# Turning a self attention's heads to rows with VectorE's block transpose, and moving work at the ends of layers

## The edit

The self attention loses the pieces back0 and back1. VectorE reads the banks of V0 and V1 itself, turns 32x32 blocks, inverts the sums and divides; the scatter has four transfers (one for each 32 partitions) in place of two, the regrouping four in place of one, and the residual comes at i == 8 in place of 3. In the other three attentions the store of the heads is issued by ScalarE's queue. The last batch's normalisation is VectorE's in the first, the cross and the shared attention and in the last feed-forward. In the first attention half of the rates' loads go to ScalarE's queue, the rates are turned after the first pieces, ScalarE copies the first two xT, and the turning for the next layer is split over two steps.

```diff
-    "self": ((("V1", -1), ("k", 4)), (("back0", -1), ("back1", -1), ("q", 4)), (("V0", 0), ("xT", 5)), (("v", 1),)),
+    "self": ((("V1", -1), ("k", 4)), (("q", 4),), (("V0", 0), ("xT", 5)), (("v", 1),)),
...
         def scatter(u):
-            wait(sp, scattered, 32 * u)
+            wait(sp, scattered, 64 * u)
+            sp.wait_ge(divided, u + 1)
+            for j in range(4):
+                sp.dma_start(by_head[u, j].rearrange("q (b i) d -> i (q b) d", i=32), heads[32 * j:32 * j + 32, :, :]).then_inc(scattered, 16)
...
+        def turn_values(u, half):
+            name = f"V{half}"
             dve.wait_ge(made[name], u + 1)
+            wait(dve, divided, u)
+            blocks_of = slice(half * 2 * (S // 32), (half + 1) * 2 * (S // 32))
+            nc.vector.transpose(heads_b[:, blocks_of, :], bank(name, u)[:, :].rearrange("p (b i) -> p b i", i=32)).then_inc(moved[name], 1)
+
+        def normalise(u):
...
+            nc.vector.reciprocal(row_sum[:, :], heads_b[:, :, DH]).then_inc(summed, 1)
+            dve.wait_ge(summed, u + 1)
+            nc.vector.tensor_tensor(heads[:, :, :], heads_b[:, :, 0:DH], row_sum[:, :].unsqueeze(2).broadcast_to([P, QUADS * (S // 32), DH]),
+                                    ALU.mult).then_inc(divided, 1)
...
-                if own and i == 7 and in_range(n - 1):
-                    normalise(n - 1, 0)
-                    normalise(n - 1, 1)
+                if own and i == 5 and in_range(n - 1):
+                    turn_values(n - 1, 1)
+                    normalise(n - 1)
+                if own and i == 12 and in_range(n):
+                    turn_values(n, 0)
...
+        def save_heads(u):
+            wait(act, heads_saved, 16 * u)
+            act.wait_ge(moved["V0"], u + 1)
+            act.wait_ge(moved["V1"], u + 1)
+            nc.scalar.dma_start(heads_dram[u].rearrange("q p s -> p q s"), heads_t[:, u % 2, :, :]).then_inc(heads_saved, 16)
...
+        def norm_last():
+            u = B - 1
...
+            for t in range(NT):
+                nc.vector.tensor_scalar(x_rows(u)[:, t, :], z[:, u % 2, t, :], mean_var[:, u % 2, t, 0:1], rstd[:, t:t + 1],
+                                        ALU.subtract, ALU.mult).then_inc(normed, 1)
...
-            for a, name in enumerate(("w_q", "w_k", "b_q", "b_k")):
+            for a, name in ((0, "w_q"), (2, "b_q")):
...
+            for a, name in ((1, "w_k"), (3, "b_k")):
+                for c in range(2):
+                    nc.scalar.dma_start(rate_rows[QUADS * a:QUADS * a + QUADS, :, c, :], weights[name].rearrange("(q j) d -> q j d", j=4)).then_inc(rates_in, 16)
...
-                if n == B:
-                    for job in range(2 * EARLY):
+                if n in (B, B + 1):
+                    for job in range(EARLY * (n - B), EARLY * (n - B + 1)):
                         turn_next(job)
```

More of the change, by code:

```diff
@@ L272, in attention @@
         qk_t = sb("qk_t", [P, 2, 2 * DT, S])
-        by_head = nc.dram_tensor("by_head", [B, H, S, DH], F32, kind="Internal").ap()
-        regrouped = sb("regrouped", [P, 3, NT, D])
+        by_head = nc.dram_tensor("by_head", [B, 4, QUADS, S, DH], F32, kind="Internal").ap()
+        regrouped = sb("regrouped", [P, 2, NT, D])
         b_qk = sb("b_qk", [P, 2 * DT])
         b_v = sb("b_v", [P, D])
-        row_sum = sb("row_sum", [P, NT, H])
-        heads = sb("heads", [P, NT, D])
+        heads_b = sb("heads_b", [P, QUADS * (S // 32), 32])
+        row_sum = sb("row_sum", [P, QUADS * (S // 32)])
+        heads = sb("heads", [P, QUADS * (S // 32), DH])
     else:
@@ L307, in attention @@
     recip_saved, dense_in, heads_ready = sem("recip_saved"), sem("dense_in"), sem("heads_ready")
-    v_ready, summed = sem("v_ready"), sem("summed")
+    v_ready, summed, divided = sem("v_ready"), sem("summed"), sem("divided")
     z_done, stats_done, moments_done = sem("z_done"), sem("stats_done"), sem("moments_done")
@@ L399, in read_max @@
             sp.dma_start(rows[DH:P:32, u % 4, 0, :, :], max_dram[u].rearrange("(q j) s -> j q s", j=4)).then_inc(max_in, 16)
[L401 to L405, removed]
         def read_sums(u):
@@ L427, in scatter, with regroup @@
         def scatter(u):
-            wait(sp, scattered, 32 * u)
-            for t in range(NT):
[L430 to L438, removed]
+            wait(sp, scattered, 64 * u)
+            sp.wait_ge(divided, u + 1)
+            for j in range(4):
+                sp.dma_start(by_head[u, j].rearrange("q (b i) d -> i (q b) d", i=32), heads[32 * j:32 * j + 32, :, :]).then_inc(scattered, 16)
+        def regroup(u):
+            sp.wait_ge(scattered, 64 * (u + 1))
+            wait(sp, z_done, u - 1)
+            wait(sp, gathered, 64 * u)
+            for t in range(NT):
+                for half in range(2):
+                    sp.dma_start(regrouped[64 * half:64 * half + 64, u % 2, t, :],
+                                 by_head[u, :, 2 * t + half].rearrange("j (r i) d -> j r (i d)", i=16)).then_inc(gathered, 16)
         if cross:
@@ L455, in sync @@
                 read_max(n + 1)
-            if project and in_range(n - 1):
-                save_heads(n - 1)
             if cross and has_piece(kind, "cT", n + 4):
@@ L574, in piece @@
                 mm = values(g, u, int(name[1]))
[L575 to L579, removed]
             if name == "out":
@@ L608, in move_values @@
         def move_values(u, half):
[L609 to L612, removed]
+            wait(act, heads_saved, 16 * (u - 1))
             name = f"V{half}"
-            if earlier is not None and u < 2:
-                act.wait_ge(earlier.made["back1"], B)
             act.wait_ge(made[name], u + 1)
             nc.scalar.activation(heads_t[:, u % 2, 2 * half:2 * half + 2, :], bank(name, u)[:, :], ACT.Copy).then_inc(moved[name], 1)
+        def save_heads(u):
[3 more added lines that the diff above has]
+            nc.scalar.dma_start(heads_dram[u].rearrange("q p s -> p q s"), heads_t[:, u % 2, :, :]).then_inc(heads_saved, 16)
         def move_turned(name, u):
@@ L669, in scalar @@
                     exp(n, h)
-                if h == 3 and in_range(n - 1):
+                if h == 3 and project and in_range(n - 1):
                     move_values(n - 1, 1)
+                    save_heads(n - 1)
                 if h == 3 and own and in_range(n + 4):
@@ L675, in scalar @@
                     move_qk("q", n + 4)
-                if h == 11 and in_range(n):
+                if h == 11 and project and in_range(n):
                     move_values(n, 0)
@@ L701, in norm @@
             nc.gpsimd.tensor_tensor(rstd[:, :], var_eps[:, :], consts["minus_half"][:, 0:NT], ALU.pow).then_inc(rstd_ready, 1)
+            if project and u == B - 1:
+                return
             pool.wait_ge(rstd_ready, 2 * u + 2)
@@ L758, in invert @@
             nc.vector.reciprocal(recips[:, u % 2, :], sums[:, u % 2, :]).then_inc(recip_done, 1)
-        def normalise(u, t):
-            name = f"back{t}"
+        def turn_values(u, half):
+            name = f"V{half}"
             dve.wait_ge(made[name], u + 1)
[L763 to L768, removed]
+            wait(dve, divided, u)
+            blocks_of = slice(half * 2 * (S // 32), (half + 1) * 2 * (S // 32))
+            nc.vector.transpose(heads_b[:, blocks_of, :], bank(name, u)[:, :].rearrange("p (b i) -> p b i", i=32)).then_inc(moved[name], 1)
+        def normalise(u):
+            dve.wait_ge(moved["V0"], u + 1)
+            dve.wait_ge(moved["V1"], u + 1)
+            wait(dve, scattered, 64 * u)
+            nc.vector.reciprocal(row_sum[:, :], heads_b[:, :, DH]).then_inc(summed, 1)
+            dve.wait_ge(summed, u + 1)
+            nc.vector.tensor_tensor(heads[:, :, :], heads_b[:, :, 0:DH], row_sum[:, :].unsqueeze(2).broadcast_to([P, QUADS * (S // 32), DH]),
+                                    ALU.mult).then_inc(divided, 1)
         def residual(u):
@@ L774, in residual @@
             if own:
-                dve.wait_ge(gathered, 16 * (u + 1))
-                nc.vector.tensor_tensor(z[:, u % 2, :, :], regrouped[:, u % 3, :, :], x_rows(u), ALU.add).then_inc(z_done, 1)
+                dve.wait_ge(gathered, 64 * (u + 1))
+                nc.vector.tensor_tensor(z[:, u % 2, :, :], regrouped[:, u % 2, :, :], x_rows(u), ALU.add).then_inc(z_done, 1)
             else:
@@ L795, in statistics @@
                 nc.vector.bn_aggr(mean_var[:, u % 2, t, :], stats[:, t, :]).then_inc(moments_done, 1)
+        def norm_last():
+            u = B - 1
+            dve.wait_ge(rstd_ready, 2 * u + 2)
+            dve.wait_ge(normed, NT * u)
+            for t in range(NT):
+                nc.vector.tensor_scalar(x_rows(u)[:, t, :], z[:, u % 2, t, :], mean_var[:, u % 2, t, 0:1], rstd[:, t:t + 1],
+                                        ALU.subtract, ALU.mult).then_inc(normed, 1)
         def take_v(u):
@@ L826, in vector @@
                     statistics(n - 3)
-                if own and i == 7 and in_range(n - 1):
```

(52 more changed lines are left out.)

## What the kernel has to compute

```python
x = _layernorm(x + _L0_attn_ref(x, ...))        # causal attention on sin and cos of phases
x = _layernorm(x + _L0_xattn_ref(x, ctx, ctx))  # cross attention
x = _layernorm(x + _L0_ffn_ref(x, ...))         # gated feed-forward with fake quantisation
x = _layernorm(x + _L1_attn_ref(x, W_qkv, b_qkv))   # self attention
x = _layernorm(x + _L1_xattn_ref(x, ctx, ...))      # cross attention, keys and values shared by the heads
x = _layernorm(x + _L1_ffn_ref(x, ...))         # ternary feed-forward

def _L1_attn_ref(x, W_qkv, b_qkv):
    qkv = (x @ W_qkv + b_qkv).reshape(B, D, 3, H, p).transpose(2, 0, 3, 1, 4)
    q, k, v = (qkv[0], qkv[1], qkv[2])
    scores = jax.nn.softmax(jnp.einsum('bhip,bhjp->bhij', q, k), axis=-1)
    out = jnp.einsum('bhij,bhjp->bhip', scores, v)
    return out.reshape(B, D, N)          # heads are not brought back beside the tokens
```

## Where the time went without the edit

| | us |
|---|---|
| median of 3 runs | 1822.33 (1817.48 to 1830.67) |
| profiled execution, its own time | 1813.33 |
| span of its trace | 1811.5 |
| TensorE matmuls busy | 1574.3 (87%) |
| VectorE busy | 1178.8 (65%) |
| ScalarE busy | 1058.8 (58%) |
| GpSimd busy | 514.1 (28%) |

### Its profile

The page is one execution under the profiler, slowest core; times in us unless marked ns, Lnnn a source line. Parts: engine busy times, 40 slices in busy tenths (PEclk is TensorE's granted clock), DMA queues, the critical chain, the costliest instruction groups (busy, mean ns, idle before and its releaser), DMA issues. The chain is left out here.

```text
span 1811.5 us, 38465 instructions
## 1 busy us (share of the span) xinstructions
PE 1574.3 (87%) x14916; PEld 1057.5 (58%) x14926; DVE 1178.8 (65%) x2122; ACT 1058.8 (58%) x1630; POOL 514.1 (28%) x589
## 2 busy tenths in 40 slices
PE   5999988999997699996896999999999999944775
PEld 4777666566654344432785666666666666622554
DVE  7866745577763244989552766768576777526995
ACT  4888740566555144989221566666545666616995
POOL 2255453033344300000121001112120222255995
PEclk9999996799889699998898999999879999977888
DMA  3233337566642000122003454544544555221001
GB/s 117 91 92 102 106 109 157 109 155 139 146 94 90 13 0 16 77 105 81 1 1 68 78 92 90 84 80 88 110 106 117 146 140 137 87 64 40 30 30 36
DMA packets 240626, 155.04 MB, mean 86 GB/s; under 512 B 114752, under 2 KB 235968, under 8 KB 240448
## 3 DMA queue, kind: packets, MB, share of 16 engines
q1 hardware_dynamic: 240448, 152.58, 34.1%
HBM read 84.90 MB, written 67.63 MB: 84 GB/s over the span
## 5 line engine op out<-in xcount | busy, mean ns | idle before, releaser
L606 ACT ACTIVATE self_probs<-self_bank 128x512 f32<-128x512 f32 x512 | 268.7, 600 | 99.6 <-PE self_bank L508 97.7
L747 DVE TENSOR_REDUCE self_neg_max<-self_bank 128x2 f32<-128x512 f32 x256 | 158.9, 683 | 100.9 <-PE self_bank L516 100.7
L747 DVE TENSOR_REDUCE shared_neg_max<-self_bank 128x2 f32<-128x512 f32 x256 | 160.0, 681 | 76.1 <-PE self_bank L516 76.0
L747 DVE TENSOR_REDUCE cross_neg_max<-cross_bank 128x2 f32<-128x512 f32 x256 | 160.5, 682 | 67.3 <-PE cross_bank L516 66.7
L606 ACT ACTIVATE cross_probs<-cross_bank 128x512 f32<-128x512 f32 x256 | 134.3, 599 | 59.6 <-PE cross_bank L508 59.6
L516 PE MATMUL cross_bank<-cross_rows 16*128 16x256 f32 x1024 | 150.1, 461 | 4.7 <-DMA cross_rows<-turned 4.7
L508 PE MATMUL cross_bank<-cross_rows 17*128 17x256 f32 x1024 | 141.3, 426 | 12.0 <-ACT cross_probs L606 6.3
L516 PE MATMUL self_bank<-self_rows 16*128 16x256 f32 x1024 | 133.1, 403 | 4.9 <-DMA self_rows<-self_rows_turned 4.8
L516 PE MATMUL self_bank<-shared_k_rows,shared_rows 16*128 16x256 f32 x1024 | 135.1, 422 | 0.5 <-ACT self_probs L606 0.5
L508 PE MATMUL self_bank<-shared_rows,shared_k_rows 17*128 17x256 f32 x1024 | 130.4, 403 | 5.8 <-ACT self_probs L606 2.1
L508 PE MATMUL self_bank<-self_rows 17*128 17x256 f32 x1024 | 131.3, 396 | 3.9 <-DMA self_rows<-self_rows_turned 1.5
(11 more groups left out here) (255 smaller groups left out, 3594.0 us busy)
## 6 DMA issues: line engine op xcount, KB each, us to landing
phase_heads<-phase_heads_t SPq DMA_DIRECT2D x16, 512.0 KB, 2.9
cross_rows<-turned SPq DMA_DIRECT2D x64, 128.0 KB, 4.5
cross_heads<-cross_heads_t SPq DMA_DIRECT2D x16, 512.0 KB, 4.7
self_rows_turned<-self_qk_t SPq DMA_DIRECT2D x16, 512.0 KB, 3.2
self_rows<-self_rows_turned SPq DMA_DIRECT2D x64, 128.0 KB, 4.2
shared_heads<-self_heads_t SPq DMA_DIRECT2D x16, 512.0 KB, 3.0
turned<-cross_xc_t SPq DMA_DIRECT2D x12, 512.0 KB, 5.7
x_all<-in__x_dram SPq DMA_DIRECT2D x16, 256.0 KB, 3.9
```

What stands on the lines that cost most here:

```text
L606: nc.scalar.activation(probs[:, half, h % 8, :], bank("scores", n * H + h)[:, :], ACT.Exp, scale=exp_scale).then_inc(exp_done, 1)
L747: nc.vector.tensor_reduce(neg_max[:, u % 2, plain_head(i), :], bank("plain", u * H + i)[:, :].rearrange("p (t s) -> p t s", t=NT), AXX, AL ...
```

## On the chip

Run time went up by 6.5%.

The changed kernel takes 1936.02 us (1922.94 to 1950.38, four runs), against 1821.05 us before (four runs): a ratio of 1.0649, with a 95% interval of 1.0594 to 1.0704. It was forecast to be faster, at 1794 us.

What follows compares the result with a forecast made beforehand. TensorE was taken to be the limit in the self attention. Gains of 14 + 12 + 1.7 + 2.6 = 30 us, less 2 us for ScalarE's stores, took 1822 us to 1794 us, range 1775 to 1811.

Steps and rivals of the forecast that it cites:

- VectorE has an idle third, so 1.4 us more a batch fit: Self attention: VectorE, busy 33.41 of 50 us, can take the block transpositions, 702 ns each, 1.4 us more a batch.
- 3.5 us off the 17.5 us: Self attention: in-order VectorE frees no banks of maxima while turning blocks, so only 14 of 17.5 us are credited.
- TensorE is the limit, so 14 of its 17.5 us come back: Self attention: turning back the heads costs TensorE 17.5 us, about 1.1 us a batch; its removal gains 14 us.
- ScalarE loses copies, but it wasn't the limit: Self attention: ScalarE loses its copies, but it wasn't the limit; no gain was credited for this.
- Layer ends and beginning give 12 + 1.7 + 2.6 us: Ends of three attention layers gain 4 us each, 12 in all; the very end 1.7; split loads at the beginning 2.6.
- The 2 us taken off for ScalarE's stores: First attention: ScalarE, nearly full there, must now issue stores, which costs 2 us of the gain.
- The way to slower: VectorE's longer blocks starve TensorE, its clock falls, 1850 us: Self attention: a third, some 90 us of work, at half speed adds 45 us, about 1850 us; chance of slower 0.05.

## Review

### Why the prediction was wrong

**The main cause.** TensorE's results go through eight banks, handed out in a ring. The change put VectorE's turn of a bank of values (V0 or V1, probabilities times values) behind maxima that need TensorE's next pair of heads, two of them for V1 and one for V0, while the ring gives that bank out again to the pair after that. TensorE therefore stood still twice in nearly every batch, 1.9 us on average (52.4 us in 27 waits), and its granted clock fell to 0.70 to 0.86 in the 50 us windows from 1000 to 1400 us, where before it had been 1.00 until 1300. With the turn moved ahead of those maxima, and nothing else, the kernel took 1811.3 us instead of 1936.0, level with the kernel before (1.0012, 0.9984 to 1.0041), and the waits fell to 3.5 us. The kernel before, with nothing changed but ScalarE's copies of those banks moved behind the next pair's work, was 5.05% slower. So it is the place of the release, not the engine or its load.

**VectorE has an idle third, so 1.4 us more a batch fit.** They did fit: the transposition took 708 ns against 702 forecast, and with the turn sooner VectorE was busy 38.66 us of 50 with TensorE at the full clock. But the share of busy time was the wrong question. The prediction saw that VectorE works in order, asked only whether the banks of the maxima would come free late, and took 3.5 us off the 17.5 us that TensorE saves. This is the step that failed: the bank that came late was the values' own, and in place of 3.5 us the runs showed 52.4 us of waits and a fallen clock, together 118 us between the first and the last scores of the self attention. The order of jobs in the ring and the place in VectorE's loop, both in the program, would have shown that V1's bank is due at the second pair of heads behind V1, and that VectorE reads it only after the maxima of the first. The Trainium skill, in "PSUM — Partial Sum Buffer", section "Engine vs sequencer instructions", calls the queues of ScalarE, VectorE and GpSimd strict FIFO. The trace agrees: VectorE idles 3.17 us with a complete bank at hand, because a maximum stands first in its program.

**TensorE is the limit, so 14 of its 17.5 us come back.** Not even with the turn in its better place. With the self attention's heads as before and the rest of the change, the kernel took 1803.8 us; with VectorE's turn, sooner, 1811.3 us. From the end of one batch's maxima to the next, a step took 19.4 us with the heads as before and 18.8 to 19.2 us with VectorE's turn in most steps, so 0.2 to 0.6 us of the 1.1 us came back; TensorE was no longer full (48.88 us busy of 50, against 49.98). The last steps and the passage to the shared attention gave it away again (the last two steps took 17.7 and 20.0 us against 17.9 and 16.3). In that passage TensorE began the first scores of the shared attention with a pause of 7.21 us, against 2.58 us; the queue's eight issues a batch for scatter and regrouping, in place of three, stand ahead of the shared attention's maxima there. That these issues are the cause was not tried.

**ScalarE loses copies, but it wasn't the limit.** In the self attention this held: it was busy 31.16 us of 50 before. For the stores that it gained elsewhere see below.

**Layer ends and beginning give 12 + 1.7 + 2.6 us.** The sum held, its terms roughly: the three attentions gave some 3 us each in place of 4, the very end and the beginning more than was said. From the last scores or values to the next stage's first memset the first attention took 33.0 us instead of 36.0, the cross attention 32.2 instead of 35.4, the shared attention 27.4 instead of 30.3; the last feed-forward took 3.3 us less, and the first scores came 3.7 us sooner. That is 16.1 us against 16.3. The cross attention as a whole took 20.7 us less in the changed kernel's trace (303.7 against 324.4), but most of that isn't the change's: with all of the change but VectorE's turn it took 322.2 us, and with the code of before 317.2 us in another trace.

But all of it together, without VectorE's turn, made only 7 us (0.9964, 0.9930 to 0.9998). The 2 us taken off for ScalarE's stores were too few. From the first to the last scores the first attention took 222.2 us in that kernel and 224.2 us in the changed one, against 218.1 before, so it gave back the gain of the beginning. In the shared attention nothing had been taken off. There the store stands between two of ScalarE's copies, the later copy frees its bank later, TensorE waits 0.36 us for it in most batches (4.6 us in all), and a step takes 17.5 us instead of 17.0. It is the main cause over again, in small. That the stores alone do this, in either stage, wasn't tried.

**The way to slower: VectorE's longer blocks starve TensorE, its clock falls, 1850 us.** Half of this is what happened, at a chance of 0.05 for any slowing and at too small a price: VectorE did starve TensorE, and the clock fell. But it wasn't the length of the blocks, as the same blocks one pair sooner cost nothing of the kind. The price was also added up wrong, as 90 us of work at half speed take 90 us more and not 45. Measured, the clock cost some 69 us and the waits 45 us more: idle transpositions on TensorE ahead of the same waits brought the clock back to 1.00 and the time to 1852.5 us, with VectorE's turn where the change had put it.

### What to carry to other kernels

When the reader of a shared bank changes, write down when the ring gives that bank out again and which of the reader's earlier instructions depend on work that TensorE does in between; an in-order engine with half its time free can still release it a pair too late. Put the read ahead of the first instruction that needs TensorE's next work. A transfer issued between two such reads delays the second. Price a recurring pause twice, once as the pause and once as the clock that it takes down.

### What the hardware showed that was not expected

Pauses of some 2 us, two in a batch of 27 us, brought the granted clock of the 50 us windows from 1.00 to between 0.70 and 0.86. The same matmuls show both levels. Projection of the values (L520) in the changed kernel, that kernel's window for it, and the same projection with the turn one pair sooner:

```profile
1120.23 3.78 PE L520 MATMUL self_bank<-self_w_w_v,self_x_t 128*128 128x256 f32 x8
```

```profile
1120.20:1124.00 3.80, 3.80 (x16) 2.58 (x12) 1.50 (x3) 1.08 (x2) 0.00 (x0) 0.50 0.15 46
```

```profile
1115.49 1.99 PE L520 MATMUL self_bank<-self_w_w_v,self_x_t 128*128 128x256 f32 x8
```

These eight matmuls took 3.78 us at a granted clock of 0.50 (1.2 GHz), behind a wait of 1.67 us that ended at 1118.3 us, and 1.99 us at 1.00 (2.4 GHz).

More work on TensorE, transpositions that nothing reads, made the kernel faster: 1852.5 us in place of 1936.0, a ratio to the kernel before of 1.0248 in place of 1.0649. The Trainium skill says, in "TensorE: Matmul & The Clock Gate", Part 1, "the default state is throttled, and activity releases the throttle"; the trace of that kernel agrees, with its clock at 1.00 from 1150 to 1200 us against 0.70.

With nothing but ScalarE's copies moved behind the next pair's work in the kernel before, the pauses were 1.6 us, two in batches of 24 to 26 us, and the clock stayed at 0.90 to 0.93 from 1000 to 1300 us. The pauses were shorter by a fifth, the fall smaller by half or more, so the cost of a pause in clock wasn't proportional to its length. In the last 75 us of that self attention the clock stood at 0.73 and 0.74, and why is open.
